# A decoder layer: two banks of masked retention products and the masked queries on ScalarE and GpSimd

**Profile.** The page is one execution under the profiler, slowest core; times in us unless marked ns, Lnnn a source line. Parts: engine busy times, 40 slices in busy tenths (PEclk is TensorE's granted clock), DMA queues, the critical chain, the costliest instruction groups (busy, mean ns, idle before and its releaser), DMA issues. The chain is left out here.

```text
span 583.0 us, 18134 instructions
## 1 busy us (share of the span) xinstructions
PE 511.4 (88%) x5391; PEld 413.8 (71%) x5392; DVE 439.8 (75%) x1470; ACT 420.1 (72%) x1288; POOL 318.4 (55%) x497
## 2 busy tenths in 40 slices
PE   3689999989989989999899897756689999999984
PEld 2457777777777677676777676445689999999931
DVE  2458899999999999999999997754446556666425
ACT  2547999899899889899889896544536556556516
POOL 0523434446656646656656655124757787777700
PEclk9758999999999999999999998885879999999998
DMA  7443000000100100100100100011222222222175
GB/s 233 155 177 136 12 20 10 13 19 20 33 27 19 35 24 20 34 25 21 39 20 20 34 16 25 11 42 42 75 61 72 69 62 71 69 61 71 46 236 196
DMA packets 30953, 34.58 MB, mean 59 GB/s; under 512 B 5608, under 2 KB 24300, under 8 KB 30496
## 3 DMA queue, kind: packets, MB, share of 16 engines
q1 hardware_dynamic: 26496, 25.07, 13.9%
q0 software_dynamic: 4384, 8.60, 4.4%
HBM read 22.49 MB, written 11.61 MB: 58 GB/s over the span
## 5 line engine op out<-in xcount | busy, mean ns | idle before, releaser
L891 ACT ACTIVATE hT<-bank,w_cur 128x128 f32<-128x128 f32 x284 | 80.6, 373 | 60.9 <-PE bank L667 60.7
L1033 DVE TENSOR_REDUCE mx<-bank 128x4 f32<-128x512 f32 x128 | 84.3, 681 | 7.5 <-PE bank L520 6.9
L1429 POOL DMA_INDIRECT y_by_token<-y_sb,y_ids x71 | 76.5, 1077 | 20.3 <-issue 16.6
L1039 DVE TENSOR_TENSOR y_all<-bank,mx 128x512 f32<-128x512 f32 x128 | 86.5, 677 | 0.0
L667 PE MATMUL bank<-xtT,w_cur 128*128 128x128 f32 x568 | 80.4, 288 | 4.8 <-DVE xtT L1241 4.2
L676 PE MATMUL bank<-w_sb,hT 128*128 x568 | 77.1, 281 | 0.7 <-ACT hT L891 0.7
L667 PEld LDWEIGHTS bank<-xtT,w_cur 128*128 128x128 f32 x568 | 73.8, 203 | 5.3 <-DVE xtT L1241 4.4
L775 ACT ACTIVATE y_all<-bank 128x512 f32<-128x512 f32 x128 | 74.3, 617 | 4.3 <-PE bank L530 4.2
L530 PE MATMUL bank<-ident_sb,y_all 128*128 128x128 f32 x512 | 75.9, 283 | 0.3 <-DVE y_all L1039 0.2
L1371 POOL DMA_INDIRECT rows_by_expert<-row_buf,dest x64 | 64.0, 1000 | 17.2 <-issue 15.3
L676 PEld LDWEIGHTS bank<-w_sb,hT 128*128 128x128 f32 x568 | 71.2, 198 | 1.1 <-issue 0.9
(11 more groups left out here) (158 smaller groups left out, 1083.0 us busy)
## 6 DMA issues: line engine op xcount, KB each, us to landing
xt<-rows_by_expert SPq DMA_DIRECT2D x71, 65.0 KB, 1.8
y_all<-y_by_token SPq DMA_DIRECT2D x16, 256.0 KB, 6.0
w1b_sb<-in_w1b SPq DMA_DIRECT2D x1, 2576.0 KB, 9.7
xT<-in_x_T SPq DMA_DIRECT2D x32, 64.0 KB, 1.8
ctxT<-in_ctx_T SPq DMA_DIRECT2D x32, 64.0 KB, 2.8
w_sb<-in_w SPq DMA_DIRECT2D x1, 2048.0 KB, 8.6
out<-y_all SPq DMA_DIRECT2D x8, 256.0 KB, 2.4
x_all<-in_x SPq DMA_DIRECT2D x1, 1536.0 KB, 6.7
```

The lines of the kernel that those rows point to most:

```text
L891: act.activation(hT[r % HSLOT][:, c, :], UP[r % USLOT][:, c * TILE:(c + 1) * TILE], ACT.Gelu, bias=w1_cur[r][:, F + c:F + c + 1]).then_inc ...
L1033: v.tensor_reduce(mx[:, G * j:G * j + G], SC[j][:].rearrange("p (g s) -> p g s", g=G), AX.X, ALU.max).then_inc(x_max, 1)
L1039: v.tensor_tensor(s_sub[:, j, :].rearrange("p (g s) -> p g s", g=G), SC[j][:].rearrange("p (g s) -> p g s", g=G), mx[:, G * j:G * j + G].u ...
L1429: g.indirect_dma_start(y_rows, bass.IndirectOffsetOnAxis(ap=y_ids[r][:, 0:1], axis=0), y_sb[r][:], None, bounds_check=NOWHERE - 1, oob_is_ ...
```

**Timings so far.**

- median of three runs: 580.49 us (576.01 to 580.69)
- profiled execution, its own time: 584.74 us
- its span, first to last instruction: 583.0 us
- mean granted TensorE clock: 0.944 of full speed
- busy over the span: TensorE / VectorE / ScalarE / GpSimd: 511.4 / 439.8 / 420.1 / 318.4 us

**Reference program.**

```python
scores = jnp.einsum('bhtd,bhsd->bhts', Q, K) / scale
ret = jnp.einsum('bhts,bhsd->bhtd', scores * Dmask[None], V)      # Dmask: decay of each head
ln = (ret - mu) / jnp.sqrt(var + LN_EPS) * ln_gamma + ln_beta
return ln * swish(x @ Wg + bg) @ Wo + bo                          # retention
...
attn = jax.nn.softmax(q @ k / sqrt(8)); out = attn @ v @ o_w.T + o_b   # cross attention
...
h = gelu(x @ w1[e] + b1[e]); expert_out = h @ w2[e] + b2[e]       # mixture, two experts per token
...
x = _layernorm(x + retention(x))
x = _layernorm(x + cross_attention(x, ctx_1024))
x = _layernorm(x + mixture(x))
```

**Patch.** Bank 2 goes the way of bank 3: ScalarE copies both banks to SBUF (`ret_raw` has two places) and GpSimd multiplies both by the decay; VectorE keeps banks 0 and 1. ScalarE copies queries and keys out of PSUM in one instruction, and GpSimd, as its first work of a step, makes the four masked queries in one product with a broadcast mask. Some work changes its place in an engine's list: on VectorE the second softmax maximum comes before the shift of the normalisation, the reciprocal of the cross attention before the retention's normalisation, and two router operations after the cross attention's tail; on ScalarE an exponential of the router comes earlier; on TensorE the key projection comes before the query projection.

```diff
+RAW = 2
-        kT = sb("kT", [D, S])
+        qk_sb = sb("qk_sb", [D, 2, S])
-        ret_raw = sb("ret_raw", [S, G * S])
+        ret_raw = sb("ret_raw", [S, RAW, G * S])
 # TensorE
-                    wait(pe, ret_masked, 3 * (b2 + 1))
-                    wait(pe, ret_last_ready, b2 + 1)
+                    wait(pe, ret_masked, (J - RAW) * (b2 + 1))
+                    wait(pe, ret_last_ready, RAW * (b2 + 1))
...
-                    mm(MA[:, 0:S], W["q_w"], x1T[:], start=True, stop=True)
-                    mm(MA[:, S:2 * S], W["k_w"], ctxT[b3 % 2][:], start=True, stop=True).then_inc(proj_x, 1)
+                    mm(MA[:, S:2 * S], W["k_w"], ctxT[b3 % 2][:], start=True, stop=True)
+                    mm(MA[:, 0:S], W["q_w"], x1T[:], start=True, stop=True).then_inc(proj_x, 1)
...
-                    wait(pe, qk_ready, 5 * (b1 + 1))
-                    scores(kT, qg, ret_scores)
+                    wait(pe, qk_ready, b1 + 1)
+                    wait(pe, qg_ready, b1 + 1)
+                    scores(qk_sb[:, 1, :], qg, ret_scores)
...
-                    wait(pe, ret_masked, 3 * upto(b1))
-                    wait(pe, ret_raw_ready, upto(b1))
+                    wait(pe, ret_masked, (J - RAW) * upto(b1))
+                    wait(pe, ret_raw_ready, RAW * upto(b1))
 # ScalarE
-                    act.activation(kT[:], MB[:, S:2 * S], ACT.Copy).then_inc(qk_ready, 1)
-                    for g in range(G):
-                        act.activation(qg[:, g, :], MB[:, 0:S], ACT.Copy, scale=mask_cols[:, g:g + 1]).then_inc(qk_ready, 1)
+                    act.activation(qk_sb[:].rearrange("p k s -> p (k s)"), MB[:, 0:2 * S], ACT.Copy).then_inc(qk_ready, 1)
...
+                if batch(i - 1) is not None and batch(i - 1) < NB - 1:
+                    gate_exp(batch(i - 1))
...
-                if batch(i - 1) is not None and batch(i - 1) < NB - 1:
-                    gate_exp(batch(i - 1))
...
-                    wait(act, ret_last_ready, b1)
-                    act.activation(ret_raw[:], SC[J - 1][:], ACT.Copy).then_inc(ret_raw_ready, 1)
+                    for k in range(RAW):
+                        wait(act, ret_last_ready, RAW * (b1 - 1) + k + 1)
+                        act.activation(ret_raw[:, k, :], SC[J - RAW + k][:], ACT.Copy).then_inc(ret_raw_ready, 1)
 # VectorE
+                if on(b4):
+                    softmax_max(1)
                 if on(b3) or on(b6):
...
-                    softmax_max(1)
                     softmax_sub(0)
...
+                if on(b5):
+                    wait(dve, x_back, b5 + 1)
+                    v.reciprocal(den_r[:].unsqueeze(2), heads(T0[:], DH, DH + 1)).then_inc(den_ready, 1)
                 if on(b2):
                     wait(dve, ret_rstd_ready, b2 + 1)
...
                     gate_sums(n2)
-                    hot_positions(n2)
-                if on(b5):
-                    wait(dve, x_back, b5 + 1)
-                    v.reciprocal(den_r[:].unsqueeze(2), heads(T0[:], DH, DH + 1)).then_inc(den_ready, 1)
...
-                if n2 is not None:
-                    destinations(n2)
...
+                if n2 is not None:
+                    hot_positions(n2)
...
                     decayed(0)
+                if n2 is not None:
+                    destinations(n2)
+                if on(b1):
                     decayed(1)
...
-                if on(b1):
-                    decayed(2)
 # GpSimd
+                if on(b1):
+                    wait(pool, qk_ready, b1 + 1)
+                    wait(pool, ret_scores, 4 * b1)
+                    g.tensor_tensor(qg[:], qk_sb[:, 0:1, :].to_broadcast([D, G, S]),
+                                    mask_cols.unsqueeze(2).to_broadcast([D, G, S]), ALU.mult).then_inc(qg_ready, 1)
                 if on(b3):
...
-                    wait(pool, ret_raw_ready, b1 + 1)
                     wait(pool, ret_pv, b1)
-                    g.tensor_tensor(p_ret[:, J - 1, :], ret_raw[:], decay_sb[:, J - 1, :], ALU.mult).then_inc(ret_last_ready, 1)
+                    for k in range(RAW):
+                        if b1 == 0:
+                            pool.wait_ge(ld_decay[J - RAW + k], 16)
+                        wait(pool, ret_raw_ready, RAW * b1 + k + 1)
+                        g.tensor_tensor(p_ret[:, J - RAW + k, :], ret_raw[:, k, :], decay_sb[:, J - RAW + k, :],
+                                        ALU.mult).then_inc(ret_last_ready, 1)
```

More of the change, by code:

```diff
@@ L297, in decoder_layer @@
         shift_ready = sem("shift_ready")
+        qg_ready = sem("qg_ready")
         gate_s_ready = sem("gate_s_ready")
@@ L574, in step @@
                 if on(b3) or on(b6):
-                    wait(pe, qk_ready, 5 * upto(b1))
+                    wait(pe, qk_ready, upto(b1))
                     if on(b3):
@@ L1403, in step @@
                 if on(b1):
-                    if b1 == 0:
-                        pool.wait_ge(ld_decay[J - 1], 16)
-                    wait(pool, ret_raw_ready, b1 + 1)
                     wait(pool, ret_pv, b1)
-                    g.tensor_tensor(p_ret[:, J - 1, :], ret_raw[:], decay_sb[:, J - 1, :], ALU.mult).then_inc(ret_last_ready, 1)
+                    for k in range(RAW):
[4 more added lines that the diff above has]
+                                        ALU.mult).then_inc(ret_last_ready, 1)
                 b12 = i - 12
```

**Forecast.** The prediction took a loop through GpSimd as the new bound of the attention steps: 0.15 us saved over 26 steps with sends and 0.3 over some eight earlier, 6 us in all, giving 575 us (561 to 588).

**After the run.** The edit cost 1.9% of the run time.

| | before | after |
|---|---|---|
| median of the runs | 580.59 us (576.01 to 582.20) | 590.89 us (589.64 to 591.96) |
| ratio after to before | | 1.019 (95% interval 1.0156 to 1.0224) |
| span of the profiled execution | 583.0 us | 588.6 us |
| mean granted TensorE clock in it | 0.944 | 0.961 |
| busy over the span: TensorE / VectorE / ScalarE / GpSimd | 511.4 / 439.8 / 420.1 / 318.4 us | 510.2 / 424.4 / 406.4 / 389.9 us |

The kernel became 1.9% slower, although VectorE has 15 us less to do and ScalarE 14 us less. The profiled execution of before had the lower granted clock and took 584.74 us, more than its median, so the two spans lie closer than the medians.

What follows compares the result with a forecast made beforehand.

Steps and rivals of the forecast that it cites:

- VectorE is relieved by 0.68 us a step: In the 32 attention steps, one of VectorE's three decay products goes; 22 us in all if VectorE alone set the pace.
- GpSimd takes over as the bound: In the attention steps, GpSimd's work rises from 6.46 to 9.05 us, 9.5 with gaps before sends; most of 0.68 us lost.
- A loop of 10.3 to 10.6 us: Chain through GpSimd in an attention step: 9.5 us of work and gaps, plus 0.8 to 1.1 us of remaining wait.
- forecast gain of 0.15 us a step: Saving claimed for the 26 attention steps with sends, beside 0.3 us over some eight earlier ones; 6 us in all.
- old length of 10.67 us: Attention step before the change, from a stretch of 15 steps, with 10.3 us of VectorE work; compared with the new loop.
- The slower case: Masked query behind GpSimd's sends makes the tail product late: loop 10.9 us, kernel 588 us; slower by over 1%: chance 0.25.

**Why the prediction was wrong.**

I forecast 575 us (561 to 588); it took 590.9 us, 1.9% longer than before.

**The main cause.** The second bank of products on ScalarE and GpSimd slows the kernel. Put alone on the kernel before, it gave 592.1 us against 580.0; taken out of the changed kernel, with everything else left, it gave 582.2 us against 581.1. VectorE's product of 0.68 us became a 0.56 us copy and a 1.26 us product that come one after another, in a chain that closes on itself once a step: raw copies, GpSimd's products, the values matmuls, TensorE up to the query projection, ScalarE's list up to the next raw copies. The plain step (one with little router work) went from 10.53 to 10.79 us. The second bank alone made it 11.07, and all of the change but the second bank 10.37: the bank costs 0.42 to 0.54 us a plain step, and the rest of the change gives back 0.16 to 0.28. With the second product halved and the second copy cut to a quarter, which leaves part of the computation out, the plain step of the changed kernel came to 10.39 us and the kernel to 577.2 us; either cut alone gave 0.08 us or nothing, because a second chain of nearly the same length, from the second raw copy over the cross scores and VectorE's softmax back to ScalarE, holds the step as soon as the first is relieved.

**VectorE is relieved by 0.68 us a step.** This held: in the stretch from 150 to 310 us VectorE was busy 145.76 us against 154.84, and one product of three was gone. I was right that the gain would not come through whole; none of it did.

**GpSimd takes over as the bound.** Half right, and for a wrong reason: GpSimd's products lie in one of the two chains, but the other does not pass through GpSimd. I added up its whole list, 9.5 us of work and a wait. But the plain step is 10.79 us in steps 7 to 9, where GpSimd sends nothing, as in those with sends, and the second bank alone was as slow with GpSimd busy 113 us of 160 as the whole change with 127. It is not how much GpSimd does, but that TensorE's values wait for the end of its second product, and the cross scores for the end of ScalarE's second copy.

**A loop of 10.3 to 10.6 us.** This is the step that failed: the length of the loop was GpSimd's work and waits added up. The prediction named the right chain (the values matmuls wait for two products in a row after the raw copy) and gave it no time. The trace of before had it (timeline, one step):

```profile
243.30 1.29 POOL L1408 TENSOR_TENSOR y_all<-ret_raw,y_all 128x512 f32<-128x512 f32 x1 [1.50 <-ACT ret_raw L850]
...
245.16 1.95 PE L537 MATMUL bank<-y_all,values_pad 128*32 128x128 f32 x64
```

The single product ended at 244.59 us and TensorE started the values at 245.16: 0.57 us of room for another product of 1.26 us. The forecast gain of 0.15 us a step was a loss of 0.25 in the plain steps, and from step 5 to step 33 the steps lost 7.1 us. The old length of 10.67 us, beside which the loop was put, was itself off: it is 160 us over 15 steps, while the trace has plain steps of 10.53 us and, over eight steps with the router's work in them, 10.86 on average. Beside a plain step of 10.53 us a loop of 10.3 to 10.6 was hardly a gain.

**Nothing was counted at the start.** In the first steps the engines wait for one another. The masked queries stand in GpSimd's list behind an addition that waits for the load of x until 13.7 us; TensorE waits 3.14 us for them, and the retention scores began at 15.27 us in place of 13.12, as the trace of before has it:

```profile
13.12 2.09 PE L520 MATMUL bank<-qg,kT 32*128 32x512 f32 x8
```

The second product then delays the first values, for which TensorE waits 2.58 us. In the traces, the fourth step's `x1n` came at 26.7 us before, at 29.2 with the masked queries and the reordering alone, at 29.3 with the second bank alone, and at 31.5 with both: 2.5 us each, 4.7 us together. Whether the masked queries or the reordering cost the first of these was not tried apart. The 7.1 and the 4.7 us make 11.8, beside 10.3 us between the medians, but no pair of traces shows this sum: the traced run of before had a lower granted clock from 30 to 50 us (0.50 and 0.64 in its two halves, after the change 0.66 and 1.00), and at step 5 the changed kernel was 2.0 us behind it, at step 33 9.1. How much of the 4.7 us is left at the end is not shown.

**The slower case.** I put 588 us on the slower side, through masked queries that make GpSimd's tail product late. The time was near, the mechanism was not: with the masked queries left on GpSimd and the second bank returned, a plain step took 10.37 us, less than before. What that kernel won there it lost in the steps with the router's ranks (11.65 us and more each time, before 10.78 in some rounds and 11.74 in others), where a VectorE operation on 4 columns took 1.20 us beside GpSimd's product.

**The reordering.** With the second softmax maximum put back behind the shift (a small VectorE operation of the normalisation), the changed kernel took 593.3 us, a plain step 10.91. The shift then ran into GpSimd's products and took 0.37 us in place of 0.15. The other moves were not tried one by one.

**What to carry to other kernels.**

Taking work from the fullest engine helps only if the new place is not in a chain that closes once a step; before moving a product, look at the room between the end of its neighbour and the first use (here 0.57 us for another 1.26), not at how busy the receiving engine is. When a cut of one suspected cost changes nothing, try it together with the next one: two chains of nearly equal length hide each other, and only the pair shows them. Work given to an engine whose list begins with a wait for a load also delays the start, here by 2.5 us at the fourth step together with the reordering, whatever the steady state does.

**What was not expected of the hardware.**

Small VectorE operations with two SBUF operands wait for a running GpSimd product: `hot` took 0.21 us on average before, 0.72 us in the changed kernel (where it met the masked queries on GpSimd) and 0.31 us with the half product, which let the masked queries start earlier. In the run with the second maximum put back, the shift beside the products ended 0.02 us after they did; with the second bank returned, an operation of 128x4 took 1.20 us and ended 0.03 us after the product beside it. One `hot` of the changed kernel started during the masked queries, at 210.03 us, and ended at 210.85: after them (210.35) and after the addition behind them (210.75), which had started at 210.30. VectorE's maxima, which read PSUM, stayed at 0.68 us beside the same products. The Trainium skill, in SBUF — State Buffer, section "SBUF: two separate sides", says that the port pair shared by VectorE and GpSimd is an exclusive lock, which an operation of VectorE with two SBUF inputs needs as well as one of GpSimd that reads SBUF, and that whoever comes second waits for the whole instruction; the 0.37 and 1.20 us agree with it. The wait of `hot` for two instructions in a row is what the trace shows; no run here takes it apart.

GpSimd's masked-query product, of the same 128x512 shape but with broadcast operands, took 1.05 us, where its product of two full tensors took 1.28 us; the prediction had used 1.29 for both.
